# Routing program of a mixture layer: statistics and weight loads moved inside it, barriers skipped, order of the later norms changed

**Profiler page.** The page is one execution under the profiler, slowest core; times in us unless marked ns, Lnnn a source line. Parts: engine busy times, 40 slices in busy tenths (PEclk is TensorE's granted clock), DMA queues, the critical chain, the costliest instruction groups (busy, mean ns, idle before and its releaser), DMA issues. The chain is left out here.

```text
span 3471.6 us, 48615 instructions
## 1 busy us (share of the span) xinstructions
PE 2820.5 (81%) x16340; PEld 2057.5 (59%) x16340; DVE 1773.3 (51%) x2690; ACT 1730.4 (50%) x3845; POOL 1597.2 (46%) x1408
## 2 busy tenths in 40 slices
PE   4888888888864599999956887778778537999998
PEld 2444444444433488888835555555555426888887
DVE  6999999999973111111026666666666620111110
ACT  4888888888746211111126556655766561111111
POOL 4888988988854311111106535543554261111111
PEclk8999999999996799999977988788889758999999
DMA  4672222222225421221024134323522272131110
GB/s 146 174 183 92 74 68 74 71 69 69 74 75 201 174 72 69 93 100 69 15 83 124 73 111 135 110 77 110 147 85 90 73 250 103 70 123 70 70 71 15
DMA packets 162074, 343.12 MB, mean 99 GB/s; under 512 B 16712, under 2 KB 110347, under 8 KB 153633
## 3 DMA queue, kind: packets, MB, share of 16 engines
q1 hardware_dynamic: 142656, 289.09, 26.1%
q0 software_dynamic: 17920, 50.50, 4.3%
q10 hardware_dynamic: 1248, 0.31, 0.0%
HBM read 228.92 MB, written 115.12 MB: 99 GB/s over the span
## 5 line engine op out<-in xcount | busy, mean ns | idle before, releaser
L660 POOL TENSOR_TENSOR ssm_hh<-ssm_hh,ssm_crep 128x1024 f32<-128x1024 f32 x256 | 605.3, 2367 | 123.8 <-DVE ssm_hh L821 119.3
L821 DVE TENSOR_TENSOR_SCAN ssm_hh<-ssm_Ad,ssm_slot 128x1024 f32<-128x1024 f32 x256 | 584.3, 2283 | 20.6 <-DVE ssm_slot L815 0.5
L398 PE MATMUL ssm_yps<-ssm_hh,ssm_diag 128*128 128x512 f32 x1024 | 503.6, 597 | 12.4 <-POOL ssm_hh L660 12.3
L534 ACT ACTIVATE ssm_vT<-ssm_xn,ssm_BT 128x256 f32<-128x256 f32 x960 | 407.6, 495 | 0.0
L388 PEld LDWEIGHTS ssm_slot<-g_ident,ssm_vT 128*128 128x128 f32 x2048 | 231.1, 142 | 292.6 <-DVE ssm_hh L821 152.5
L388 PE MATMUL ssm_slot<-g_ident,ssm_vT 128*128 128x128 f32 x2048 | 298.8, 280 | 90.7 <-DVE ssm_hh L821 58.7
L524 ACT ACTIVATE ssm_Ad<-ssm_delta,ssm_negA 128x1024 f32<-128x1024 f32 x256 | 293.9, 1148 | 136.5 <-DVE ssm_hh L821 128.3
L1899 POOL TENSOR_TENSOR gla_Fr<-gla_Fr,gla_later 128x512 f32<-128x512 f32 x256 | 323.7, 1295 | 76.4 <-DMA gla_Fr<-gla_frow 76.4
L1171 ACT ACTIVATE f1e_h<-f1e_psH 128x512 f32<-128x512 f32 x160 | 95.6, 597 | 492.7 <-PE f1e_psH L1139 492.7
L1171 ACT ACTIVATE f2e_h<-f2e_psH 128x512 f32<-128x512 f32 x160 | 95.6, 597 | 491.8 <-PE f2e_psH L1139 491.8
L815 DVE SCALAR_TENSOR_TENSOR ssm_slot<-ssm_Ad,ssm_slot 128x1024 f32<-128x1024 f32 x256 | 309.7, 1210 | 25.3 <-PE ssm_slot L388 21.1
(11 more groups left out here) (326 smaller groups left out, 4487.8 us busy)
## 6 DMA issues: line engine op xcount, KB each, us to landing
ssm_crep<-ssm_crows SPq DMA_DIRECT2D x128, 512.0 KB, 3.7
gla_Fr<-gla_frow SPq DMA_DIRECT2D x64, 1024.0 KB, 4.7
slots<-g_zero SPq DMA_DIRECT2D x54, 771.0 KB, 7.7
f1e_rows<-slots SPq DMA_DIRECT2D x40, 514.0 KB, 10.2
f2e_rows<-slots SPq DMA_DIRECT2D x40, 514.0 KB, 10.2
f1w<-in_W SPq DMA_DIRECT2D x16, 1024.0 KB, 7.8
f2w<-in_W SPq DMA_DIRECT2D x16, 1024.0 KB, 7.9
g_xres<-in_x SPq DMA_DIRECT2D x8, 1024.0 KB, 11.8
```

Source lines behind the costliest of these rows:

```text
L398: last = nc.tensor.matmul(yps[:, c, h * HALF:(h + 1) * HALF], diag[:, k, :], hh[t % RING][:, h * HALF:(h + 1) * HALF], start=(n == 0), sto ...
L534: ins = a.activation(vT[N % 2][:, q, :], xn[b % 2][:, q, :], ACT.Copy, scale=BT[b % 2][:, q % 2, q // 2, n:n + 1])
L660: p_.tensor_tensor(hh[t % RING][:, :], hh[t % RING][:, :], crep[N % 3][:, :], ALU.mult).then_inc(s_hc, 1)
L821: v.tensor_tensor_scan(hh[t % RING][:, :], Ad[t % 3][:, :], slot[t % 2][:, :], 0.0, ALU.mult, ALU.add).then_inc(s_h, 1)
```

**Old kernel.**

- time, median of 3 (lowest, highest): 3468.12 us (3465.16, 3470.78)
- profiled execution: time, span: 3473.43 us, 3471.6 us
- mean granted TensorE clock: 0.916 of full speed
- busy share: PE, VectorE, ScalarE, GpSimd: 81%, 51%, 50%, 46%
- chain that ended last: TensorE in the second expert stage: 8.0% L1139, 8.0% L1150, 0.5% L1126

**Reference program.**

```python
x = x + _L0_attn_a_ref(_layernorm(x), ...)
x = x + _L0_ffn_ref(_layernorm(x), L0_ffn_Wr, L0_ffn_W1, L0_ffn_W2)
x = x + _L0_attn_b_ref(_layernorm(x), ...)
x = x + _L0_ffn_ref(_layernorm(x), L0_ffn_Wr, L0_ffn_W1, L0_ffn_W2)

def _L0_ffn_ref(x, Wr, W1, W2):            # 8 experts, cap = 1.25 * tokens / 8
    t = x.reshape(-1, D)
    probs = softmax(t @ Wr)
    idx, pmax = argmax(probs), max(probs)
    onehot = one_hot(idx, E)
    pos = sum(cumsum(onehot, axis=0) * onehot, axis=-1) - 1
    kept = pos < cap
    disp = zeros((E * cap, D)).at[idx * cap + minimum(pos, cap - 1)].add(t * kept)
    h = relu(einsum('ecd,edf->ecf', disp, W1))
    eout = einsum('ecf,efd->ecd', h, W2)
    return where(kept, eout[flat] * pmax, t)
```

**Patch.** The statistics of the norm and the loads of constants and weights become parts of the routing program. `start` has a barrier only where there are semaphores to raise. The statistics use two tiles of the routing as scratch. ScalarE waits for `s_one` ahead of the residual's update instead of ahead of the first copy. Norm 2 is split: the half whose ring place is free comes ahead of group 1, the other half behind it.

```diff
         for s in self.ordinary:
             self.nc.sync.sem_inc(s, 1)
-        self.nc.all_engine_barrier()
+        if self.ordinary:
+            self.nc.all_engine_barrier()
...
-def norm_stats(nc, g, tag):
...
-def route(nc, g, dram, tag, slots, dst, s_fill, k, s_k):
+def route(nc, g, dram, tag, slots, dst, s_fill, k, s_k, w1, w2, s_w):
...
             def _(sp):
+                for out, src in k.loads:
+                    sp.dma_start(out, src).then_inc(s_k, 16)
+                for q in range(2):
+                    load_expert(sp, dram, w1[q], w2[q], s_w[q], q)
...
                     for j in range(Q):
-                        pe.wait_ge(s_xn, n * U + 4 * j + 4)
+                        pe.wait_ge(s_xn, n * U + (4 * j + 4 if n != 2 else HB + 2 * j + 2))
...
+                a.preload_act_table_set("natural_log_exp_and_others")
+                a.wait_ge(s_ve, 1)
+                a.activation(y0[:, :], ve[:, :], ACT.Ln).then_inc(s_ln, 1)
+                a.wait_ge(s_ln, 1)
+                a.activation(y0[:, :], y0[:, :], ACT.Exp, scale=-0.5).then_inc(s_y0, 1)
                 a.wait_ge(s_k, k.loaded)
-                a.wait_ge(s_one, 2)
                 for n in range(NG):
                     copy_x(n, 0)
...
                     copy_x(n, 1)
+                    a.wait_ge(s_one, 2)
                     a.wait_ge(s_xn, (n + 1) * U)
...
-                def norm(n):
-                    for h in (2 * n, 2 * n + 1):
-                        if h >= RING:
-                            v.wait_ge(*scattered(h - RING))
+                def stats():
+                    st, mean, rstd = g.st, g.mean, g.rstd
+                    dm, yy = r1, mb
...
+                    v.tensor_tensor(rstd[:, :], yy[:, :], y0[:, :], ALU.mult).then_inc(s_rs, 1)
+                    v.wait_ge(s_rs, 11)
+
+                def norm(n, ts=range(4)):
                     for j in range(4):
-                        for t in range(4):
+                        for t in ts:
                             i = n * U + j + 4 * t
+                            h = 2 * n + t // 2
+                            if h >= RING and j == 0 and t % 2 == 0:
+                                v.wait_ge(*scattered(h - RING))
...
+                stats()
                 norm(0)
...
-                v.memset(tot[:, :, :], 0.0).then_inc(c.sem, 1)
-                c.count()
                 norm(1)
-                for n in range(NG):
-                    group(n)
-                    if n + 2 < NG:
-                        norm(n + 2)
+                group(0)
+                norm(2, (0, 1))
+                group(1)
+                norm(2, (2, 3))
+                norm(3)
+                group(2)
+                group(3)
...
-        for out, src in k.loads:
-            nc.sync.dma_start(out, src).then_inc(s_k, 16)
-        for q in range(2):
-            load_expert(nc.sync, dram, w1[q], w2[q], s_w[q], q)
-        norm_stats(nc, g, tag + "n_")
-        route(nc, g, dram, tag + "r_", slots, dst, s_fill, k, s_k)
+        route(nc, g, dram, tag + "r_", slots, dst, s_fill, k, s_k, w1, w2, s_w)
         experts(nc, g, dram, tag + "e_", slots, dst, w1, w2, s_w)
```

More of the change, by code:

```diff
@@ L885, in route @@
         r1, mb = m.sb("r1", [P, NT]), m.sb("mb", [P, NT])
+        ve, y0 = m.sb("ve", [P, NT]), m.sb("y0", [P, NT])
         rows = m.sb("rows", [P, RING * HB, ROW])
@@ L898, in route @@
         s_xn, s_tp, s_xT, s_lp, s_lT, s_ls, s_lg, s_dv = (fixed(n) for n in ("s_xn", "s_tp", "s_xT", "s_lp", "s_lT", "s_ls", "s_lg", "s_dv"))
-        s_ex, s_oh, s_cum, s_row, s_xc, s_base, s_bs, s_one = (
-            fixed(n) for n in ("s_ex", "s_oh", "s_cum", "s_row", "s_xc", "s_base", "s_bs", "s_one"))
+        s_ex, s_oh, s_cum, s_row, s_xc, s_base, s_bs, s_one, s_ve, s_ln, s_y0, s_rs = (
+            fixed(n) for n in ("s_ex", "s_oh", "s_cum", "s_row", "s_xc", "s_base", "s_bs", "s_one", "s_ve", "s_ln", "s_y0", "s_rs"))
         s_sc = [fixed(f"s_sc{j}") for j in range(RING)]
@@ L995, in _ @@
                 fl = lambda t: t[:, :, :].rearrange("p e i -> p (e i)")
-                def norm(n):
-                    for h in (2 * n, 2 * n + 1):
-                        if h >= RING:
-                            v.wait_ge(*scattered(h - RING))
+                def stats():
+                    st, mean, rstd = g.st, g.mean, g.rstd
+                    dm, yy = r1, mb
+                    v.tensor_tensor(dm[:, :], st[:, :, 1], st[:, :, 4], ALU.subtract).then_inc(s_rs, 1)
+                    v.tensor_tensor(mean[:, :], st[:, :, 1], st[:, :, 4], ALU.add).then_inc(s_rs, 1)
+                    v.tensor_tensor(ve[:, :], st[:, :, 2], st[:, :, 5], ALU.add).then_inc(s_rs, 1)
+                    v.wait_ge(s_rs, 3)
+                    v.tensor_tensor(dm[:, :], dm[:, :], dm[:, :], ALU.mult).then_inc(s_rs, 1)
+                    v.tensor_scalar(mean[:, :], mean[:, :], 0.5, None, ALU.mult).then_inc(s_rs, 1)
+                    v.wait_ge(s_rs, 5)
+                    v.tensor_scalar(dm[:, :], dm[:, :], 0.25, EPS, ALU.mult, ALU.add).then_inc(s_rs, 1)
+                    v.wait_ge(s_rs, 6)
+                    v.scalar_tensor_tensor(ve[:, :], ve[:, :], 1.0 / D, dm[:, :], ALU.mult, ALU.add).then_inc(s_ve, 1)
+                    v.memset(tot[:, :, :], 0.0).then_inc(s_rs, 1)
+                    v.wait_ge(s_y0, 1)
+                    v.tensor_tensor(yy[:, :], y0[:, :], y0[:, :], ALU.mult).then_inc(s_rs, 1)
+                    v.wait_ge(s_rs, 8)
+                    v.tensor_tensor(yy[:, :], yy[:, :], ve[:, :], ALU.mult).then_inc(s_rs, 1)
+                    v.wait_ge(s_rs, 9)
+                    v.tensor_scalar(yy[:, :], yy[:, :], -0.5, 1.5, ALU.mult, ALU.add).then_inc(s_rs, 1)
+                    v.wait_ge(s_rs, 10)
+                    v.tensor_tensor(rstd[:, :], yy[:, :], y0[:, :], ALU.mult).then_inc(s_rs, 1)
+                    v.wait_ge(s_rs, 11)
```

**After the run.** The edit saved 1.3% of the run time.

The changed kernel takes 3417.26 us (median; 3415.59 to 3431.55) beside 3466.64 us for the kernel before: a ratio of 0.9869, 95% interval 0.9837 to 0.9900. The change makes the kernel faster by 49 us at the median, 35 to 57 by the interval: 1.3%. The forecast was 3434 us, and its range of 3425 to 3445 does not hold the time.

What follows compares the result with a forecast made beforehand. GpSimd's 64 scatters in a row bound the routing stages; 11 + 5.7 + 0.6 + 0.7 = 18 us a stage, 36 us for both, less 2 us for weights in flight, gave 3434 us, range 3425 to 3445.

Steps and rivals of the forecast that it cites:

- The head: Before each routing stage's first scatter: earlier statistics, no barrier behind them and ScalarE waiting only for constants; about 11 us.
- The step that failed: ScalarE's chain of copies, scores and slots, which sets the first scatter, moves up by about 11 us.
- The gaps: GpSimd's idle time ahead of groups 1 and 2: 5.7 and 0.6 us saved a stage.
- norm 2 no longer standing ahead of group 1's indices: Ahead of group 1, about 1 us of GpSimd's 6.68 us idle time should stay: 5.7 us saved a stage.
- norm 3's first tiles: Ahead of group 2 the gap mostly stays; only norm 3's first two tiles start early, 0.6 us a stage.
- The deduction for weights in flight: 2 us set against the gain for loads of weights still in flight under the earlier scatters.
- the skipped barrier ahead of the experts: One barrier less before the experts gives perhaps 0.7 us a stage.
- The strongest objection: Shifted start leaves an expert stage's TensorE at a lower clock, ending near 3480 us; chance of slower 0.02.

Runs made afterwards that it cites:

- the other pair: No edit: the changed kernel run again as it is, 3422.46 us, and the kernel before as it is, 3463.81 us in its turn.

**Why the forecast had the direction and the mechanism right and the size too small.**

**The main cause.** The kernel is 45 to 49 us faster at the median because GpSimd's chain of 64 scatters starts earlier in each of the two routing stages and has shorter gaps. The two stages together went from 291.8 to 247.9 us in one pair of profiles and from 291.7 to 252.1 in another, 44 and 40 us less. Of the 44, the head (from the end of the last statistics to the first scatter) gave 28.0 us (35.6 to 22.2 and 36.0 to 21.4), the gaps between the four groups of scatters 14.5 (14.8 to 9.6 and 18.8 to 9.5), and the hand-over from the last scatter to the experts' first matmul 2.0; the scatters themselves took 0.3 longer. In the other pair these were 26.8, 12.2 and 0.8 us. The experts behind the stages took 573 us before and after, so all of it arrived at the end. With one part of the change undone at a time the kernel took 3433.8 us (the old order of the norms), 3437.7 (the loads ahead of a barrier) and 3439.7 (ScalarE's old wait), where the whole change took 3417.3 and, repeated, 3422.5.

**The head: right in its three parts, short of a fourth.** For the head the forecast took 11 us a stage: the statistics no longer wait for SyncE's eleven loads, the barrier behind them goes, and ScalarE's first copy no longer waits for the whole of norm 0. In the first stage these measured 6.1 us (7.57 to 1.48), 1.3 us and 4.1 us (5.60 to 1.48 from the norm's start to the copy), 11.5 in all; in the second stage they come to 12.2. The runs confirm the two large parts: with the loads put back ahead of a barrier the first scatter came 6.5 us later in both stages, and with ScalarE's wait put back it came 6.0 and 4.5 us later.

The step that failed is the assumption that from ScalarE's first copy to the first scatter nothing changes. That stretch went from 18.1 to 16.2 us in the first stage and from 18.0 to 15.5 in the second (in the other pair of profiles from 18.6 to 16.2 and from 17.4 to 16.7). In all four, the first scores (the matmuls that form the router's scores of the first group) became 1.72 us shorter on TensorE; in the last of them the way from the copy to the scores took 1.0 us of that back. In the first stage the scores took 3.64 us at a granted clock of 0.51 (the level of 1.2 GHz) and now take 1.92 at 1.00 (2.4 GHz). Before, TensorE did 16 transposes, stood for 3.06 us until ScalarE, which had started late, had copied out the first of its four PSUM banks, and did the other 16; now it does 32 in a row. So the head gave 13.4 and 14.6 us (13.8 and 13.0 in the other pair) where 11 were forecast.

A rival is that TensorE's shorter idle time ahead of the transposes (8.9 us instead of 16.3) raised the clock, and not the unbroken run. The kernel with the loads put back speaks against it: TensorE was idle for 15.2 us there, did the 32 transposes in a row, and the scores took 1.92 us. Over sixteen routing stages in eight profiles the scores of the first group took 1.92 us in all eight where ScalarE did not wait for norm 0, and 3.64 in six of the eight where it did. So the unbroken run goes with the higher clock, but something that these edits do not set lets it rise in two of eight broken runs too. The Trainium skill, "TensorE: Matmul & The Clock Gate", Part 1, says that the array runs at half its clock by default, that activity releases it, and that the point of release varies from run to run. The split of six and two fits that.

**The gaps: near in sum, the second stage not read.** The groups count from 0. For each stage 5.7 us were forecast from norm 2 no longer standing ahead of group 1's indices, and 0.6 from norm 3's first tiles, 12.6 for both stages; 14.5 and, in the other pair of profiles, 12.2 were measured. The first stage's gaps shrank by 5.2 us in all (4.2 ahead of group 1, 1.0 ahead of group 2). The forecast took the second stage to be like the first, but before the change its gaps were 7.65, 8.30 and 2.89 us where the first had 6.68, 6.69 and 1.43, and they shrank by 9.3 us (7.4 in the other pair). For that stage the term was too small by 3 us (1 in the other pair), for the first too large by 1. That the order makes the gap is shown both ways: with the old order alone put back into the changed kernel the idle time ahead of group 1 returned to 5.7 and 6.7 us and the kernel took 3433.8 us, and with the new order alone in the old kernel that idle time fell to 3.1 and 3.5 and the kernel took 3455.4 us beside 3465.9.

**The deduction for weights in flight: not needed.** 2 us were set against the gain because the experts' weights would still be in flight under the earlier scatters. The sixteen scatters of the first group took 20.2 us on GpSimd before and after.

**What the range left out.** Of the 34 us forecast, 22 were for the two heads; they gave 5 to 6 more. The deduction of 2 us and, in the first pair of profiles, 2 us of the gaps were also missing. With these the routing accounts for 40 to 44 us, near 3423 to 3427 us at the median, about the lower end of the range. The rest of the measured difference lies outside the routing. In the first pair of profiles the attention layer, which the change does not touch, was 13 us shorter; in the other pair 3.9. It took 962 to 975.5 us over eight profiles and differed by 7 us between two executions of the same changed kernel. A forecast range of 20 us around a routing estimate had no room for this together with an undersized head. Whether the change has a small effect of its own on that layer is not settled: the mean is 973.1 us over three profiles with the old head and 969.4 over five with the new head or most of it. Nor was the skipped barrier ahead of the experts tried by itself: 1.4 us were forecast for both stages, and the hand-over shrank by 2.0 and 0.8.

**The strongest objection did not occur.** The forecast feared that the shifted start would leave an expert stage at a lower clock for a while. The experts' granted clock stayed at 1.00 in both stages, and their length moved by under 1 us.

**What to carry to other kernels.**

When a stage repeats in a program, read the gaps of every instance; the gaps of the second routing here were 4 us longer than those of the first. When a wait in front of one engine is removed, follow the chain through to its end once more: ScalarE's earlier copies not only started sooner, they kept TensorE's work unbroken, and the matmuls behind it took 1.92 us instead of 3.64. A barrier behind a run of DMA issues makes every engine wait for SyncE's issue time, some 6 us for eleven loads here, although none needs the data yet; put the issues inside the program and let each engine wait for its own data.

**What the runs showed of the hardware beyond the forecast.**

- The gap ahead of the last group follows TensorE's clock. In the eight of sixteen routing stages where that group's scores took 1.92 us, GpSimd's idle time ahead of its scatters was 0.74 to 1.43 us; in the eight where they took 3.64, it was 2.89 to 3.50. A row of slow matmuls of under 4 us shows directly on GpSimd.
- Executions of one and the same program differ by up to 18 us of some 3450. The expert stages, at a granted clock of 0.99 to 1.00, do not take part in that: they took 572 to 573.4 us in every profile.
